# Turning the normed tiles of a self-attention stage: VectorE block transposes and a trip through memory against identity products

## The edit

VectorE now turns 32x32 blocks of the normed tiles into a new tile `blocks`. SyncE writes that tile to a scratch tensor in memory (1 MB), and reads it back in four pieces of 256 KB, which puts each block on its right partitions, over the normed tile itself (`xn3` or `xl`). ScalarE takes the high part and VectorE the low part from there and no longer from PSUM. The identity products of the steps go; those ahead of the first step and for the halves of the last remain. ScalarE takes the high parts of the feed-forward input two behind eviction 6 and two behind eviction 7, in place of one each behind evictions 3 to 6. In phase B, TensorE no longer waits for `cd_out` ahead of the scores.

```diff
                     if project:
                         pe.wait_ge(q_in[par], q_count())
                         pe.wait_ge(m1_out, p * 4 + 2)
-                        pe.wait_ge(cd_out, p * 4 + 2)
                         pe.wait_ge(bd_out, p * 4 + 2)
...
+        blocks = sb("blocks", [P, C, TILES, C, S])
...
+        def landed(x, c):
+            return x.rearrange("p g (t c q) -> p g t c q", t=TILES, q=S)[:, :, :, c]
+
+        def tokens(y, c):
+            return y[:, c, :].rearrange("p (t g q) -> p g t q", g=C, q=S)
...
             def load_xl(s):
-                wait(sp, t2_mm, s * 4)
+                sp.wait_ge(t2_lo, s * 4)
                 sp.dma_start(xl, scr["x2_sup"][s]).then_inc(xl_in, 16)
...
+            def move(x, scratch, count, turned_sem, out_sem, in_sem):
+                sp.wait_ge(turned_sem, count)
+                sp.dma_start(scratch.rearrange("g i k x -> (g i) (k x)"),
+                             blocks[:].rearrange("p k t c q -> p (k t c q)")).then_inc(out_sem, 16)
+                sp.wait_ge(out_sem, count * 16)
+                for k in range(C):
+                    sp.dma_start(x[k * S:(k + 1) * S],
+                                 scratch[:, :, k].rearrange("g i x -> i g x")).then_inc(in_sem, 16)
+
             def step(s, prev=True, more=True):
                 if more:
                     load_xl(s + 1)
+                if prev:
+                    move(xn3, scr["t3"], s, t3_turned, t3_out, t3_in)
+                if more:
+                    move(xl, scr["t2"], s + 1, t2_turned, t2_out, t2_in)
                 for t in range(TILES):
                     tile_turn(s, t, prev)
...
                 if prev:
                     add_bias(s - 1)
-                    pool.wait_ge(t3_mm, s * 4)
+                    pool.wait_ge(t3_lo, s * 4)
...
-            def high(s, c, mm, hi_sem, hi, free, count):
-                act.wait_ge(mm, s * 4 + (c + 1))
+            def high(c, x, in_sem, moves, hi_sem, hi, free, count):
                 if c == 0:
-                    wait(act, free, count)
-                act.copy(hi[:, c, :], ps[:, TRN[c % 2], :]).then_inc(hi_sem, 1)
+                    act.wait_ge(in_sem, moves * MOVED)
+                    act.wait_ge(free, count)
+                act.copy(tokens(hi, c), landed(x, c)).then_inc(hi_sem, 1)
...
                 for n in range(9):
                     evac(n)
-                    if prev and 0 <= n - TURN3 < C:
-                        high(s - 1, n - TURN3, t3_mm, t3_hi, xt3_hi, out_mm, s * 4)
+                    if prev and n in (6, 7):
+                        for c in ((0, 1), (2, 3))[n - 6]:
+                            high(c, xn3, t3_in, s, t3_hi, xt3_hi, out_mm, s * 4)
...
-            def low(s, c, hi_sem, lo_sem, hi, lo):
+            def low(s, c, x, hi_sem, lo_sem, hi, lo):
                 dve.wait_ge(hi_sem, s * 4 + (c + 1))
-                dve.tensor_tensor(lo[:, c, :], ps[:, TRN[c % 2], :], hi[:, c, :].bitcast(F32),
+                dve.tensor_tensor(tokens(lo, c), landed(x, c), tokens(hi, c).bitcast(F32),
                                   ALU.subtract).then_inc(lo_sem, 1)
+
+            def turn_blocks(x, count, normed, turned_sem, other_out, other_count):
+                dve.wait_ge(normed, count)
+                wait(dve, other_out, other_count * 16)
+                for t in range(TILES):
+                    i = dve.transpose(blocks[:, :, t].rearrange("p k c q -> p c k q"),
+                                      x[:, t, :].rearrange("p (c k q) -> p c k q", c=C, q=S))
+                i.then_inc(turned_sem, 1)
...
                 if prev:
                     ln3(s - 1)
+                    turn_blocks(xn3, s, xn3_done, t3_turned, t2_out, s)
                 if more:
                     ln2(s + 1)
...
                 if prev:
                     for c in range(C):
-                        low(s - 1, c, t3_hi, t3_lo, xt3_hi, xt3_lo)
+                        low(s - 1, c, xn3, t3_hi, t3_lo, xt3_hi, xt3_lo)
+                if more:
+                    turn_blocks(xl, s + 2, xn2_done, t2_turned, t3_out, s)
...
                 for n in range(9):
                     block(n)
-                    if prev and 0 <= n - TURN3 < C:
-                        turn_chunk(s - 1, n - TURN3, xn3, xn3_done, t3_mm, t3_lo)
...
                 feed(3)
-                turn2(0)
                 out(0)
                 values(3)
-                turn2(1)
                 out(1)
-                turn2(2)
                 out(2)
-                turn2(3)
                 out(3)
```

More of the change, by code:

```diff
@@ L1145, in phase_c @@
         t3_mm, t3_hi, t3_lo = sem("t3_mm"), sem("t3_hi"), sem("t3_lo")
+        t2_turned, t2_out, t2_in = sem("t2_turned"), sem("t2_out"), sem("t2_in")
+        t3_turned, t3_out, t3_in = sem("t3_turned"), sem("t3_out"), sem("t3_in")
+        MOVED = C * 16
         qkv_mm, qkv_evac = sem("qkv_mm"), sem("qkv_evac")
@@ L1154, in phase_c @@
         block = ctx.enter_context(nc.Block())
-        TURN3 = 3
         LAST = NSUP - 1
+        def landed(x, c):
+            return x.rearrange("p g (t c q) -> p g t c q", t=TILES, q=S)[:, :, :, c]
+        def tokens(y, c):
+            return y[:, c, :].rearrange("p (t g q) -> p g t q", g=C, q=S)
         def half_tiles(h):
@@ L1298, in high2 @@
                     if more:
-                        high(s + 1, c, t2_mm, t2_hi, xt2_hi, qkv_mm, s * 12 + 12)
+                        high(c, xl, t2_in, s + 1, t2_hi, xt2_hi, qkv_mm, s * 12 + 12)
                 for n in range(9):
                     evac(n)
-                    if prev and 0 <= n - TURN3 < C:
-                        high(s - 1, n - TURN3, t3_mm, t3_hi, xt3_hi, out_mm, s * 4)
+                    if prev and n in (6, 7):
+                        for c in ((0, 1), (2, 3))[n - 6]:
+                            high(c, xn3, t3_in, s, t3_hi, xt3_hi, out_mm, s * 4)
                     if not prev and n in (3, 7):
@@ L1323, in _ @@
             for c in range(C):
-                high(0, c, t2_mm, t2_hi, xt2_hi, None, 0)
+                act.wait_ge(t2_mm, c + 1)
+                act.copy(xt2_hi[:, c, :], ps[:, TRN[c % 2], :]).then_inc(t2_hi, 1)
             self_weight_high(act, w, 2)
@@ L1329, in _ @@
                 for c in range(C):
-                    act.wait_ge(t3_mm, (LAST + h) * 4 + (c + 1))
+                    act.wait_ge(t3_mm, h * 4 + (c + 1))
                     act.copy(xt3_hi[:, c, half_columns(h)], ps[:, TRN[c % 2], half_columns(h)]).then_inc(t3_hi, 1)
@@ L1340, in ln3 @@
                 dve.wait_ge(x3_done, s * 4 + 4)
-                wait(dve, t3_mm, s * 4)
                 layer_norm(dve, res, xn3, w, xn3_done, step3, s * LN_STEPS)
@@ L1403, in low2 @@
                     if more:
-                        low(s + 1, c, t2_hi, t2_lo, xt2_hi, xt2_lo)
+                        low(s + 1, c, xl, t2_hi, t2_lo, xt2_hi, xt2_lo)
                 if prev:
                     ln3(s - 1)
+                    turn_blocks(xn3, s, xn3_done, t3_turned, t2_out, s)
                 if more:
@@ L1432, in step @@
                         dve.wait_ge(x3_done, s * 4 + 2)
-                        wait(dve, t3_mm, s * 4)
                         half_ln3(0)
             for c in range(C):
-                low(0, c, t2_hi, t2_lo, xt2_hi, xt2_lo)
+                dve.wait_ge(t2_hi, c + 1)
+                dve.tensor_tensor(xt2_lo[:, c, :], ps[:, TRN[c % 2], :], xt2_hi[:, c, :].bitcast(F32),
+                                  ALU.subtract).then_inc(t2_lo, 1)
             self_weight_low(dve, w, 2)
@@ L1536, in values @@
                     i.then_inc(pv_mm, 1)
-                def turn2(c):
-                    if more:
-                        turn_chunk(s + 1, c, xl, xn2_done, t2_mm, t2_lo)
                 pe.wait_ge(t2_lo, s * 4 + 4)
@@ L1596, in program @@
     scr_p = nc.dram_tensor("p_scratch", [C, S, C, 8 * S], F32, kind="Internal").ap()
+    scr_t2, scr_t3 = (nc.dram_tensor(f"t{k}_scratch", [C, S, C, TILES * P], F32, kind="Internal").ap()
+                      for k in (2, 3))
     scr = {
+        "t2": scr_t2, "t3": scr_t3,
         "p": scr_p,
```

## The computation

```python
x = x + cross_attention(layernorm(x), ctx, mask)          # 16 heads of 32
x = x + self_attention(layernorm(x), Wqkv, Wout)          # below
x = x + layernorm(x) @ W[idx] + b[idx]                    # idx: argmax over 8 matrices

def self_attention(x, Wqkv, Wout):
    q, k, v = split(einsum('btd,ed->bte', x, Wqkv))       # 16 heads of 32
    scores = clip(q @ k.T * SCALE, -10, 10) + causal_mask
    return einsum('btd,ed->bte', softmax(scores) @ v, Wout)
```

## Where the time went without the edit

| what | value |
|---|---|
| time, median of 3 | 2363.87 us |
| the profiled execution: time / span | 2364.27 / 2362.6 us |
| mean granted TensorE clock | 0.988 of full speed |
| TensorE busy | 2288.4 us, 97% |
| VectorE busy | 1670.6 us, 71% |
| ScalarE busy | 1300.2 us, 55% |
| GpSimd busy | 649.0 us, 27% |
| 2000 to 2070 us, inside phase C: busy TensorE / VectorE / ScalarE | 70.00 / 50.40 / 23.35 us |
| identity products of L1459 in the trace | 240, of about 0.27 us from start to end each |
| one step of phase C (eviction of block 0 at 2001.89 and at 2069.95) | 68.06 us |
| DMA in phase C, 1862 to 2280 us | 45 GB/s |

### Its profile

The page is one execution under the profiler, slowest core; times in us unless marked ns, Lnnn a source line. Parts: engine busy times, 40 slices in busy tenths (PEclk is TensorE's granted clock), DMA queues, the critical chain, the costliest instruction groups (busy, mean ns, idle before and its releaser), DMA issues. The chain is left out here.

```text
span 2362.6 us, 75074 instructions
## 1 busy us (share of the span) xinstructions
PE 2288.4 (97%) x28192; PEld 2023.2 (86%) x28192; DVE 1670.6 (71%) x4736; ACT 1300.2 (55%) x3163; POOL 649.0 (27%) x490
## 2 busy tenths in 40 slices
PE   6999999999999999999999999999976999999998
PEld 5889999999999999999999999999975787878786
DVE  7757777777777777777777677777774776676656
ACT  3456666666666666666666666666644323333331
POOL 0024334334334333333333433433412100011110
PEclk9999999999999999999999999999998999999999
DMA  5444444444444444544544544444443011111101
GB/s 183 161 132 151 159 144 144 155 152 142 160 149 138 160 151 141 160 152 135 160 149 139 163 151 135 155 152 144 151 161 114 19 54 55 43 41 40 44 27 54
DMA packets 172940, 296.62 MB, mean 126 GB/s; under 512 B 20436, under 2 KB 102356, under 8 KB 172884
## 3 DMA queue, kind: packets, MB, share of 16 engines
q1 hardware_dynamic: 172884, 295.85, 38.7%
HBM read 203.50 MB, written 92.27 MB: 125 GB/s over the span
## 5 line engine op out<-in xcount | busy, mean ns | idle before, releaser
L175 POOL TENSOR_TENSOR split_lo<-raw,split_hi 128x512 fp32r<-128x512 f32 x256 | 326.5, 1296 | 1130.6 <-DVE raw L159 1130.4
L707 ACT ACTIVATE b_sm<-b_sm,b_rinv 128x256 f32<-128x256 f32 x512 | 218.7, 499 | 177.0 <-DVE b_rinv L788 177.0
L996 PE MATMUL b_ps<-wv_hi,split_hi 128*128 128x256 f32 x1024 | 297.7, 291 | 0.0
L996 PE MATMUL b_ps<-split_hi,wk_hi 128*128 128x256 f32 x1024 | 293.4, 286 | 3.1 <-DVE b_kt L939 3.1
L996 PE MATMUL b_ps<-wv_hi,split_lo 128*128 128x256 f32 x1024 | 291.8, 285 | 4.6
L699 ACT ACTIVATE b_sm<-b_sm,b_low 128x257 f32<-128x257 f32 x512 | 255.0, 500 | 73.2 <-DVE b_low L774 73.1
L996 PE MATMUL b_ps<-split_hi,wk_lo 128*128 128x256 f32 x1024 | 288.8, 282 | 0.0
L996 PE MATMUL b_ps<-wv_lo,split_hi 128*128 128x256 f32 x1024 | 287.5, 281 | 0.0
L996 PE MATMUL b_ps<-split_lo,wk_hi 128*128 128x256 f32 x1024 | 286.7, 280 | 0.0
L175 POOL TENSOR_TENSOR split_lo_rest<-sums,split_hi_rest 128x512 fp32r<-128x512 f32 x192 | 259.8, 1381 | 22.2 <-ACT split_hi_rest L166 22.2
L774 DVE CUSTOM_DVE_ANT_0 b_sm<-b_ps,b_mask 128x257 f32<-128x257 f32 x512 | 189.9, 421 | 83.1 <-issue 83.1
(11 more groups left out here) (198 smaller groups left out, 5845.2 us busy)
## 6 DMA issues: line engine op xcount, KB each, us to landing
raw<-ctx_dram SPq DMA_DIRECT2D x128, 514.0 KB, 4.6
p_scratch<-b_turned SPq DMA_DIRECT2D x128, 512.0 KB, 2.6
b_pt<-p_scratch SPq DMA_DIRECT2D x512, 128.0 KB, 2.9
b_mask_raw<-mask_dram SPq DMA_DIRECT2D x256, 64.2 KB, 2.3
a_x<-x_dram SPq DMA_DIRECT2D x8, 1024.0 KB, 5.2
b_qt<-q_scratch SPq DMA_DIRECT2D x64, 128.0 KB, 2.1
b_x<-x_dram SPq DMA_DIRECT2D x32, 256.0 KB, 4.8
x_scratch<-b_x SPq DMA_DIRECT2D x32, 256.0 KB, 5.3
```

The source lines that it names most:

```text
L175: pool.tensor_tensor(w["x_lo"][par][i], w["x_sum"][i], w["x_hi"][par][i].bitcast(F32), ALU.subtract).then_inc(w["x_lo_done"], 1)
L707: act.activation(sm[:, h, g, 0:NK], sm[:, h, g, 0:NK], ACT.Copy, scale=rinv[:, h, g:g + 1]).then_inc(norm_done, 1)
L996: last = pe.matmul(bank(i)[:, a, :], one[:, d, rows], two[:, d, :], start=(n < 4 and (a, d, k) == (0, 0, 0)), stop=((a, d, k) == (1, 1, 2) ...
```

## Forecast, written ahead of the run

TensorE's instruction stream was taken to bound the 68.06 us self-attention step. Shorter steps (-2 us), late transfers (+3.5 us) and a removed wait worth nothing summed to +1 us: 2365 us predicted, range 2350 to 2382.

## On the chip

New time over old: 0.9897, so faster.

The changed kernel takes 2340.26 us (median of 4 runs, 2337.36 to 2341.29) against 2364.27 us for the kernel before: ratio 0.9897, 95% interval 0.988 to 0.9914, 24 us faster. The profiled execution has a span of 2335.6 us, at the fast end of its runs. By the forecast 2365 us was the likeliest and 2350 us the lower bound.

A forecast was written before the change was run, and what follows sets the result against it.

The forecast's parts named there:

- a wait that was priced at nothing: Phase B, TensorE's wait for `cd_out` (K): removing it is worth nothing, as TensorE had almost no idle time there.
- the forecast's ceiling for the turns: Self-attention stage: 56 chunks of identity products at 0.43 us each, 24 us, is the most that can be won.
- The price of an identity product: TensorE between product blocks: a chunk costs 0.43 us, from ScalarE evictions 2.80 us apart without and 3.23 us with one.
- The balance in a step of the self-attention stage: Step front 1.4 us longer, four chunks behind it give back 1.7 us: -0.3 us in each of eight steps, -2 us.
- the chain from the end of ScalarE's eviction of block 6 to the value products: Self-attention step: four splits, eviction 7, last low part, new turn, softmax and its turn, ending at 2034.9 against 2033.54.
- The late transfer: Round trip of tiles through memory, about 5.6 us each way: 0.5 us added in each of seven steps, +3.5 us.
- Sum: Whole kernel: the step balance, the late transfer and the worthless wait together give +1 us.
- The turn ahead of the softmax: VectorE, before each step's first softmax: four more transposes, 2.85 us.

## Review

### Why the prediction was wrong

**The main cause: a wait that was priced at nothing.** The changed kernel took 2340 us, below the range of 2350 to 2382. The change also takes one wait out of the cross-attention phase, ahead of the last matmul of a product and the scores behind it. The forecast said that this wait is worth nothing, since TensorE had almost no idle time in that phase. That is the step that failed. With the wait alone removed the kernel took 2344.85 us against 2363.16 us, 18.3 of the 24 us of the whole change. With the wait kept but asking for a count that was reached long before, it took 2345.35 us, so the cost lay in when the count was reached and not in the instruction. The scores that follow use the K of the first sequence of the pair; the wait asked for a block of K of the second, which VectorE finishes last: at 1007.82 us in one pair, and the matmul behind the wait started at 1008.29 and not at its usual distance, 1008.04. A block finished 0.22 us ahead thus held TensorE for 0.25 us, while another wait at the same place, for a block finished 1.6 us ahead (at 1006.42), went on costing nothing when this one was gone. Why TensorE went on only 0.47 us after the write is not shown; in the self-attention stage the value products started 0.05 us after the turn that they waited for (2014.58 and 2014.63).

Why it was not seen: the forecast took idle time for stall. A matmul of that phase lasts 0.28 us from start to end while the next starts 0.12 us after it. A stall of 0.24 us therefore leaves 0.09 us between the end of one matmul (1007.92 + 0.28 = 1008.20) and the next start, and in the busy time most of it is hidden: of the 1400 us from 300 to 1700 us TensorE was not busy for 8.9 us before (busy 1391.07) and for 4.6 us in the changed kernel (1395.39), 4.3 us less, while the phase became 17.6 us shorter. The list of waits for the matmuls named only 4.6 us there, for the projection of the output. It was in the list for the weight loads, but put down to "issue" and to no releaser; here are the rows of 300 to 1700 us (us in total, times, longest), before and with the wait alone gone, 54 waits and 13.7 us fewer:

```profile
PEld b_ps L996 <- issue: 59.6, 165, 0.4
```

```profile
PEld b_ps L996 <- issue: 45.9, 111, 0.4
```

What shows the stall plainly is the distance between starts, 0.34 to 0.38 us where the others are 0.12, in each of the 55 pairs from 300 to 1700 us. 64 pairs x 0.24 us is 15 us; with the start behind it, 0.29 in place of 0.21 us, it is 20 us, of which 18 were measured.

That the whole gain of 24 us equals the forecast's ceiling for the turns (56 chunks of identity products x 0.43 us) is a coincidence: the turns gave 6 of them.

**The price of an identity product: right.** The forecast read 0.43 us for a chunk of four from the distance between evictions, 2.80 against 3.23 us. After the change the blocks come at 2.80 us up to the seventh, and the account of a step closes with this price: eight chunks at 0.43 us less 2.4 us of new waiting, read from distances between starts, is the 1.0 us that a step became shorter. The Trainium skill, "TensorE: Matmul & The Clock Gate", section "Part 4: PE-mode transpose", gives about 275 ns for a bf16 transpose of 128x128 by an identity product in one kernel; the float32 ones here last 272 ns from start to end, so the trace agrees, yet four of them take only 0.43 us of the stream, and this is the number that the forecast rightly used.

**The balance in a step of the self-attention stage: right in sign, too small.** The forecast was that the front of a step grows by 1.4 us up to the first value products, and that the four chunks behind give back 1.7 us: 0.3 us won. Measured from the first eviction of a step, the value products began at 31.65 us before (2033.54 - 2001.89) and at 32.30 us after (2014.63 - 1982.33), 0.65 us later; less 1.73 us this makes 1.1 us, where a step became 1.01 us shorter. The forecast's own terms, 13.8 us behind 2020.96, add up to 2034.8 us and not 2034.9, so its 1.4 us should have read 1.3. The term that was sized too large is the chain from the end of ScalarE's eviction of block 6 to the value products (four high parts, one more eviction, the last low part, the new turn, the softmax and its turn): 13.8 us forecast, 13.2 us measured (2001.38 to 2014.58). The new turn took 2.4 us up to the start of the softmax and not 2.85, the length of four transposes of 32x512 from which it was taken, and the softmax 2.5 us up to its turn (2009.22 to 2011.73) in place of 2.65.

**The late transfer: did not happen.** 0.5 us in each of seven steps was added for it. The write of 1 MB landed after 3.9 us and each of the four reads of 256 KB after 4.5 to 4.8 us, overlapped; the forecast had taken 5.6 us for each direction from a load of 1 MB. ScalarE did not wait for the data at all. The four 256 KB reads are issued one behind the other (1.75 us together), so by an estimate from these rows this direction took some 6 us, and the round trip 10 and not 11.2 us: issued at 1989.91, back near 1999.9, 1.5 us before ScalarE took the first high part at 2001.41.

**Sum.** With the wait put back and the turns alone, the kernel took 2357.39 us, ratio 0.9979 (0.9969 to 0.9988), where the forecast for that part was +1 us. The difference is about 7 us: 3.5 for the transfer that was not late and 4.2 for 0.7 us in each of six steps, of which some 1 us was lost again in the first step and at the end. This would have stayed inside the range; the wait alone took the result out of it.

**The turn ahead of the softmax: right as a mechanism.** The forecast named it as what makes the front longer. With the turn moved to where VectorE waits for ScalarE anyway, the kernel took 2331.81 us, and a step 66.03 in place of 67.05 us. The Trainium skill, "VectorE: DVE Perf Modes", section "The three transpose paths", says that VectorE turns 32x32 blocks on their own and not a 128x128 tile; the four reads behind each turn, which put the blocks on their partitions, are that rule in this kernel, and they had 1.5 us of slack.

**The hand-over to the self-attention stage: a side effect that the forecast did not have.** From the last eviction of the cross-attention phase to the first of the next, the three kernels with the wait gone and the one whose wait asked for the earlier count took 54.0 to 55.1 us, and the two with the wait in place 52.4 (before) and 52.3 us (turns alone). TensorE's idle time in this stretch is 27.0 us in all six; the same 369 matmuls took more busy time at a lower granted clock. The windows view (stretch, its us, TensorE busy, clock, DMA share, GB/s), before and changed:

```profile
1747.90:1800.29 52.39, 25.34 (x369) 0.71 0.44 147
```

```profile
1728.10:1783.00 54.90, 27.88 (x369) 0.66 0.47 157
```

What stays open: why the clock granted there is lower when the wait is gone. The first 137 us, which the change does not touch, took 134.7 us in the profiled execution of the changed kernel, at a granted clock of 0.99, and 135.7 to 136.9 us at 0.96 to 0.97 in the other five, two of them without the wait; this difference is not the change's. Nor was it tried what the turns of the feed-forward input and those of the next step's input give each on their own, nor whether other places for ScalarE's four high parts would take away the two waits of TensorE that are left in a step (0.9 and 0.4 us).

### What to carry to other kernels

Price a wait by the distance between the starts of the matmuls around it and not by idle time: matmuls overlap, and a stall about as short as one matmul leaves hardly a trace in busy time, but 0.24 us in each of 64 pairs and its tail were 18 us. For each wait ask which data the next instructions truly read; a wait for the neighbour's half is free only as long as that half is early, and 0.22 us was not early enough here. Where work moves to an engine with spare time, put it in front of a wait that this engine has anyway: the same turn cost 1.0 us of every step behind the last low part and nothing behind the layer norm. Before crediting a change with what a profile shows at the start or the end, compare the granted clock there: of the 3.4 us that the two profiles show won behind the first eviction of the last step, 3.0 go with the clock (85.1 us at full clock, 88.1 us at a mean of 0.96, for the same work).

### What the runs showed of the hardware

Four block transposes of 128x512 float32 took 2.48 us on VectorE, 0.62 each, and four of 32x512 took 2.85 us, 0.71 each: here a quarter of the partitions was no quicker, though these write to places that lie apart, so the sizes alone were not compared. A write of 1 MB from 128 partitions to memory landed in 3.9 us, where a load of 1 MB took 5.6 us. A semaphore wait whose count was reached long before cost nothing that could be measured over 64 pairs (2345.35 with it, 2344.85 us without); one whose count was reached 0.22 us before the matmul was due held it for 0.25 us. In the kernel before, TensorE was busy for 2.2 of the 20 us from 1760 to 1780 us, and the mean granted clock there was 0.54 of full speed, most of it at 1.2 GHz. Over the whole hand-over between the stages, idle for 27.0 us, the same 369 matmuls took from 25.3 us at a mean clock of 0.71 to 28.1 us at 0.67.
